# ODE stage: chunks in two groups, other shared loads, and matmuls of 28 columns of which 24 are zero

## What was changed

The chunks form two groups of two instead of three groups of one, two and one. BLOCKS has another order, with 10 shared loads instead of 14. The activations H1, H2, L1 and L2 get six further copies of their columns that are set to zero once and stay zero, and every matmul of the loop streams all seven copies, 28 columns, into 28 columns of PSUM. ScalarE, VectorE and the sums use the first four columns alone.

```diff
-    GROUPS = [(0,), (1, 2), (3,)]
+    GROUPS = [(0, 1), (2, 3)]
...
-    BLOCKS = [("w", 0, 2), ("h", 0, 3), ("w", 0, 0), ("w", 0, 1), ("w", 0, 3), ("h", 0, 2), ("l", 0, 2), ("hl", 0, 1),
-              ("w", 1, 0), ("w", 2, 0), ("w", 2, 3), ("hl", 0, 0), ("w", 3, 0), ("w", 3, 1), ("w", 2, 1), ("hl", 2, 0),
-              ("hl", 1, 1), ("hl", 1, 0), ("hl", 3, 0), ("w", 1, 1), ("hl", 2, 1), ("hl", 2, 2), ("hl", 3, 1), ("hl", 3, 2),
-              ("w", 3, 2), ("w", 2, 2), ("hl", 1, 2), ("l", 0, 3), ("w", 1, 2), ("w", 1, 3), ("hl", 3, 3), ("hl", 1, 3),
-              ("w", 3, 3), ("hl", 2, 3)]
+    PADS = 7
+    BLOCKS = [("w", 0, 2), ("w", 1, 1), ("w", 0, 0), ("h", 0, 1), ("w", 0, 1), ("w", 1, 0), ("w", 1, 2), ("w", 0, 3),
+              ("w", 1, 3), ("h", 0, 0), ("l", 0, 1), ("hl", 1, 0), ("hl", 0, 3), ("hl", 1, 1), ("h", 3, 1), ("h", 2, 0),
+              ("w", 3, 1), ("l", 0, 0), ("h", 3, 0), ("w", 3, 0), ("w", 2, 1), ("h", 2, 1), ("w", 2, 0), ("l", 3, 0),
+              ("l", 2, 0), ("l", 2, 1), ("l", 3, 1), ("w", 2, 3), ("w", 2, 2), ("hl", 2, 2), ("w", 3, 2), ("hl", 1, 2),
+              ("hl", 2, 3), ("hl", 3, 3), ("w", 3, 3), ("hl", 1, 3), ("hl", 3, 2), ("hl", 0, 2)]
...
-        H1, H2 = sb("H1", [P, NV, 2], F16), sb("H2", [P, NV, 2], F16)
+        H1, H2 = sb("H1", [P, PADS, NV, 2], F16), sb("H2", [P, PADS, NV, 2], F16)
...
-        L1, L2 = sb("L1", [P, NV, 2], F16), sb("L2", [P, NV, 2], F16)
+        L1, L2 = sb("L1", [P, PADS, NV, 2], F16), sb("L2", [P, PADS, NV, 2], F16)
...
+        wide = lambda x: x[:, 0:PADS * B].rearrange("p (a b) -> p a b", b=B)
...
-                ins = pe.matmul(out[:, m, 0:B], weights, x[:, columns, 0], start=False, stop=(left[m] == 0 and part != "hl"), skip_group_check=True)
+                ins = pe.matmul(wide(out[:, m]), weights, x[:, :, columns, 0], start=False, stop=(left[m] == 0 and part != "hl"), skip_group_check=True)
                 if part == "hl":
-                    ins = times_loaded(pe, out[:, m, 0:B], weights, L[:, columns, 0], left[m] == 0)
+                    ins = times_loaded(pe, wide(out[:, m]), weights, L[:, :, columns, 0], left[m] == 0)
```

More of the change, by code:

```diff
@@ L741, in flow @@
         wb3, hb = sb("wb3", [P, KH]), sb("hb", [P, NV])
-        r, y1, b2s, zero = sb("r", [P, 4, NV]), sb("y1", [P, NV]), sb("b2s", [P, NV]), sb("zero", [P, B], F16)
+        r, y1, b2s, zero = sb("r", [P, 4, NV]), sb("y1", [P, NV]), sb("b2s", [P, NV]), sb("zero", [P, PADS * B], F16)
         third, minus, twice, base = sb("third", [P, NV]), sb("minus", [P, NV]), sb("twice", [P, NV]), sb("base", [P, NV])
@@ L788, in _ @@
             sg.up(pool.memset(zero[:], 0.0), "zeros")
-            for x in (H1, H2):
-                sg.up(pool.memset(x[:, :, 1], 0.0), "zeros")
+            for x in (H1, H2, L1, L2):
+                sg.up(pool.memset(x[:], 0.0), "zeros")
             sg.up(pool.memset(h1[:, :, 1], -1.0), "zeros")
@@ L884, in _ @@
             sg.wait(pe, "rest", 2)
-            sg.wait(pe, "zeros", 1)
+            sg.wait(pe, "zeros", 5)
             for x in (p1, p2):
                 for m in range(KH):
-                    ins = pe.matmul(x[:, m, 0:B], W2[:, 0, m, 0:P], zero[:], start=True, stop=True)
+                    ins = pe.matmul(x[:, m, 0:PADS * B], W2[:, 0, m, 0:P], zero[:], start=True, stop=True)
                 sg.up(ins, "cleared")
@@ L926, in _ @@
                     sg.up(act.activation(split(q), full, ACT.Copy), "part")
-            sg.wait(act, "zeros", 3 + 1 + 4)
+            sg.wait(act, "zeros", 5 + 1 + 4)
             def steps(scale, factor):
@@ L936, in steps @@
                                 wait(act, "u1", G * (e - 1) + n + 1, w)
-                                for x in (H1, h1):
+                                for x in (H1[:, 0], h1):
                                     sg.up(act.activation(mb(cols(x[:, :, 0], q)), sums(p1[:, q[0]:q[-1] + 1]), ACT.Tanh, scale=factor[c]), "h1")
@@ L943, in steps @@
                                 wait(act, "u2", G * e + n + 1, w)
-                                for x in (H2[:, :, 0], h2[:, e, :, 0]):
+                                for x in (H2[:, 0, :, 0], h2[:, e, :, 0]):
                                     sg.up(act.activation(mb(cols(x, q)), sums(p2[:, q[0]:q[-1] + 1]), ACT.Tanh, scale=scale), "h2")
@@ L964, in _ @@
             sg.wait(dve, "v_ps", 1)
-            wide = lambda x: x.rearrange("p (m o) -> p m o", o=1).to_broadcast([P, KH, B])
+            spread = lambda x: x.rearrange("p (m o) -> p m o", o=1).to_broadcast([P, KH, B])
             sg.seq(dve, dve.tensor_copy(wb3[:], pv[:, NV:NV + KH]), "prep")
@@ L970, in _ @@
             sg.seq(dve, dve.tensor_scalar(b3dt[:], b3[:], DT, None, ALU.mult), "prep")
-            sg.seq(dve, dve.tensor_tensor(mb(y1[:]), mb(pv[:, 0:NV]), wide(b1[:]), ALU.add), "prep")
+            sg.seq(dve, dve.tensor_tensor(mb(y1[:]), mb(pv[:, 0:NV]), spread(b1[:]), ALU.add), "prep")
             sg.seq(dve, dve.tensor_reduce(wmax[:, 0:1], w2f[:].rearrange("p k n -> p (k n)"), AX.X, ALU.max, apply_absolute_value=True), "scales")
@@ L991, in _ @@
                 sg.seq(dve, dve.tensor_scalar(coefs[:, n:n + 1], py[:, 1:2], C / WMAX * c, None, ALU.mult), "scales")
-            sg.seq(dve, dve.tensor_scalar(mb(hb[:]), wide(wb3[:]), wup[:, 1:2], None, ALU.mult), "prep")
-            sg.seq(dve, dve.tensor_scalar(mb(b2s[:]), wide(b2[:]), wup[:, 0:1], None, ALU.mult), "prep")
+            sg.seq(dve, dve.tensor_scalar(mb(hb[:]), spread(wb3[:]), wup[:, 1:2], None, ALU.mult), "prep")
+            sg.seq(dve, dve.tensor_scalar(mb(b2s[:]), spread(b2[:]), wup[:, 0:1], None, ALU.mult), "prep")
             sg.wait(dve, "probe_ps", 1)
@@ L1007, in _ @@
             dve.tensor_copy(sums(p2), mb(b2s[:])).then_inc(sg.sem["ready"], 1)
-            sg.wait(dve, "zeros", 3 + 1 + 4)
+            sg.wait(dve, "zeros", 5 + 1 + 4)
             def low(H, h, L, layer, e, n, w):
                 wait(dve, f"h{layer}", 2 * (G * e + n + 1), w)
-                sg.up(dve.tensor_tensor_scan(flat(cols(L, GROUPS[n])), flat(cols(H, GROUPS[n])), flat(cols(h, GROUPS[n])), -1.0, ALU.mult, ALU.add), f"lo{layer}")
+                sg.up(dve.tensor_tensor_scan(flat(cols(L[:, 0], GROUPS[n])), flat(cols(H[:, 0], GROUPS[n])), flat(cols(h, GROUPS[n])), -1.0, ALU.mult, ALU.add), f"lo{layer}")
             with dve.Fori(0, STEPS // UN) as i:
```

## What the kernel has to compute

```python
def _mlp(y, W1, b1, W2, b2, W3, b3):
    h = jnp.tanh(y @ W1.T + b1)          # 128 -> 512
    h = jnp.tanh(h @ W2.T + b2)          # 512 -> 512
    return h @ W3.T + b3                 # 512 -> 128
def _rk4_step(y, dt, params):
    f = lambda z: _mlp(z, *params)
    k1 = f(y)
    k2 = f(y + dt / 2 * k1)
    k3 = f(y + dt / 2 * k2)
    k4 = f(y + dt * k3)
    return y + dt * (k1 + 2 * k2 + 2 * k3 + k4) / 6
y0 = x[:, 0]                             # 4 sequences
_, ys = jax.lax.scan(interval, y0, None, length=S - 1)   # S = 512
```

## Baseline

| what | before |
|---|---|
| time, median of 3 (us) | 7657.05 (7656.08 to 7659.73) |
| profiled execution, its time (us) | 7654.61 |
| profiled execution, its span (us) | 7652.8 |
| PE busy (us, share of the span) | 6975.1 (91%) |
| PE weight loads busy (us) | 6431.8 (84%) |
| VectorE busy (us) | 4228.9 (55%) |
| ScalarE busy (us) | 3810.8 (50%) |

### Its profile

How to read it: one execution, slowest core, us unless ns; L and a number is a source line. 1 busy time by engine, 2 the same in 40 slices (tenths; PEclk the granted TensorE clock), 3 DMA queues, 4 the chain that set the end, 5 groups by cost and what they waited for, 6 DMA issues and landing times. The chain is left out here.

```text
span 7652.8 us, 407459 instructions
## 1 busy us (share of the span) xinstructions
PE 6975.1 (91%) x201629; PEld 6431.8 (84%) x144393; DVE 4228.9 (55%) x21034; ACT 3810.8 (50%) x26434; POOL 1229.8 (16%) x5230
## 2 busy tenths in 40 slices
PE   8884999999999999999999999999999998638886
PEld 3221999999999999999999999999999997427774
DVE  5444555555555555555555555555555554448997
ACT  3331555445544554455445554455445543328886
POOL 1000222112211221222112221122112221010001
PEclk7785555555555555555555555555555555658897
DMA  1000000100010001000100001000100000012332
GB/s 49 1 20 30 4 4 4 43 5 4 4 43 5 4 4 43 5 4 4 43 5 4 4 4 43 5 4 4 43 5 4 4 23 5 0 53 111 121 123 81
DMA packets 45001, 186.93 MB, mean 24 GB/s; under 512 B 7155, under 2 KB 27318, under 8 KB 33030
## 3 DMA queue, kind: packets, MB, share of 16 engines
q1 hardware_dynamic: 38662, 145.18, 4.9%
q0 software_dynamic: 4480, 15.38, 0.6%
HBM read 122.93 MB, written 37.62 MB: 21 GB/s over the span
## 5 line engine op out<-in xcount | busy, mean ns | idle before, releaser
L851 PE MATMUL p<-H,W 128*128 128x4 f16 x130816 | 5594.8, 168 | 36.7 <-ACT h L938 20.3
L851 PEld LDWEIGHTS p<-H,W 128*128 128x128 f16 x130816 | 5577.0, 105 | 51.0 <-ACT h L938 17.3
L830 PE MATMUL p<-L,W 128*128 128x4 f16 x57232 | 5157.8, 164 | 17.7 <-issue 17.7
L1012 DVE TENSOR_TENSOR_SCAN L<-H,h 128x8 f16<-128x8 f16 x12264 | 2210.6, 181 | 2615.3 <-ACT h L938 1561.9
L938 ACT ACTIVATE H<-p 128x4 f16<-128x4 f32 x6132 | 1093.9, 179 | 1416.3 <-PE p L830 1193.9
L945 ACT ACTIVATE H<-p 128x4 f16<-128x4 f32 x6132 | 1087.6, 178 | 1401.4 <-DVE p L1024 892.9
L851 PE MATMUL p<-L,W 128*128 128x4 f16 x8176 | 1369.3, 167 | 14.5 <-issue 12.0
L938 ACT ACTIVATE h<-p 128x4 f32<-128x4 f32 x6132 | 1046.0, 171 | 4.8
L945 ACT ACTIVATE h<-p 128x4 f32<-128x4 f32 x6132 | 1044.7, 171 | 0.0
L851 PEld LDWEIGHTS p<-L,W 128*128 128x128 f16 x8176 | 850.4, 104 | 37.4 <-issue 30.8
L804 POOL TENSOR_TENSOR twice<-r 128x16 f32<-128x16 f32 x511 | 109.2, 214 | 2425.9 <-DVE r L1021 2425.9
(11 more groups left out here) (379 smaller groups left out, 4609.3 us busy)
## 6 DMA issues: line engine op xcount, KB each, us to landing
e_W<-w_scaled SPq DMA_DIRECT2D x23, 2304.0 KB
e_W<-w_scaled SPq DMA_DIRECT2D x23, 1152.0 KB, 5.2
raw_f<-in_spline SPq DMA_DIRECT2D x21, 1024.0 KB, 6.8
w_scaled<-raw_f SPq DMA_DIRECT2D x7, 2304.0 KB, 9.0
w_scaled<-raw_f SPq DMA_DIRECT2D x7, 1152.0 KB, 11.2
raw<-in_spline POOLq DMA_DIRECT2D x3, 1024.0 KB, 7.1
rows_in<-zeros POOLq DMA_DIRECT2D x4, 768.0 KB, 12.0
e_xs<-rows_in SPq DMA_DIRECT2D x12, 256.0 KB, 5.8
```

Source lines behind the costliest of these rows:

```text
L830: return pe.add_instruction(mybir.InstMatmult(name=nc.get_next_instruction_name(), engine=pe.engine, ins=[pe.lower_ap(x), pe.lower_ap(weig ...
L851: ins = pe.matmul(out[:, m, 0:B], weights, x[:, columns, 0], start=False, stop=(left[m] == 0 and part != "hl"), skip_group_check=True)
L1012: sg.up(dve.tensor_tensor_scan(flat(cols(L, GROUPS[n])), flat(cols(H, GROUPS[n])), flat(cols(h, GROUPS[n])), -1.0, ALU.mult, ALU.add), f"l ...
```

## Measured

The kernel now needs 3.7% less time.

| what | before | after |
|---|---|---|
| time, median (us) | 7656.57 (4 runs) | 7373.56 (7359.62 to 7378.55, 4 runs) |
| ratio, 95% interval | | 0.9627 (0.961 to 0.9643) |
| span of the profiled execution (us) | 7652.8 | 7376.7 |
| granted clock, mean of the span | 0.567 | 0.923 |
| PE busy (us, share) | 6975.1 (91%) | 6682.2 (91%) |

The account below looks back on a forecast made before the run. TensorE, with its loop through ScalarE and back, was taken as the bound: 1.20 us of matmuls plus 0.05 us of chain make 1.25 to 1.26 us per product, saving 0.11 us on 4088, 450 us: 7200 us, range 6850 to 7480.

Parts of the forecast that it names:

- stalls in which TensorE waits for the last chunk's tanh: Before w(3,0) PE skips about 0.03 us and the next four matmuls take 0.14 instead of 0.11; stalls total 0.09 us per product.
- a floor that a faster clock would lower from 27 to about 25 ns: Each matmul on TensorE pays a minimum spacing of 27 ns; at about 25 ns, 48 take 1.20 instead of 1.28 us.
- way to slower: TensorE's added columns lengthen each matmul instead of hiding and the clock stays: product 1.49 us, about 8150 us; slower 0.11.
- 31 ns per matmul: Cost of a 28-column TensorE matmul if columns add to the floor at the old clock: product 1.49 us.
- That the clock would rise: 28 columns keep TensorE's array streaming most of each slot instead of an eighth, so the clock rises from 0.50; 3 in 4.
- The stalls should nearly vanish: TensorE asks for the second group's tanh only at the 18th matmul, its low part at the 27th; 0.09 us nearly goes.
- 0.05 us of chain left in a product: Time per product kept beyond the 1.20 us of 48 matmuls, giving 1.25 to 1.26 us.
- the 1.20 us of the forecast: TensorE's 48 matmuls of a product if the floor falls to about 25 ns, an estimate, at a risen clock.
- The forecast's 7530 us: Kernel time if the clock stays old: 28 ns per matmul on TensorE, about 1.34 us per product.
- That loads overlap: TensorE's weight loads, raised from 34 to 38 per product, run beside the matmuls.

## Review

### Why the kernel became faster, and by less than forecast

**The main cause.** Two effects of about the same size add up. With the new groups and order alone, matmuls still 4 columns wide and the clock still 0.50, the kernel took 7489.18 us, 165 less than the kernel before beside it (7654.29). With the 28-column matmuls alone, in the old groups and order, the clock rose to 0.98 and it took 7524.05 us, 130 less. Together that would be 295; the change gave 283 (7656.57 to 7373.56).

**Why groups and order help.** The forecast saw stalls in which TensorE waits for the last chunk's tanh, and expected fewer. With the new groups and order alone that held: at the old clock, and with the same 26.7 ns between starts, what stalls add to a product fell from 87 to 44 ns, which is 176 us on 4088 products. Those at the third group's tanh and low part went with the third group. VectorE's seed of the next sums is not the cause, though the records name it for 203.5 of the 212.6 us of every 1000 in which ScalarE waits ahead of the first tanh of H2, one of the two hidden layers, before. For the other, H1, where it is not named, that wait is 211.0 us, and in both halves the tanh starts 261 ns after the matmul that ends its sums. What the order gives without the groups was not tried.

**Why a doubled clock gives so little.** The forecast took the cost of a matmul for a floor that a faster clock would lower from 27 to about 25 ns, and this held: starts are 26.7 ns apart at 0.50 and 25.0 at 0.98. With 48 columns instead of 28 the kernel took 7415.44 us in one run, 42 more; the twenty columns lengthen a single matmul by 9 ns, and had they added that to all 48 of a product, it would have been over 1700. The Trainium skill, TensorE: Matmul & The Clock Gate, section "Wait — 56ns, not 53.3ns?", puts the least distance between starts at about 25 ns however few the columns; the trace agrees with 25.0 ns at full clock. The forecast's way to slower, columns that add to the floor, did not come about; its 31 ns per matmul were too few for it, as 24 more columns at its own 3.3 ns for four are 20 ns on top of 27.

**That the clock would rise** was given 3 in 4, from the columns streamed, and it rose. Before, TensorE was 98% busy by the records with 4-column matmuls and stayed at 0.50 all through the stage.

**The step that failed** is "The stalls should nearly vanish", with 0.05 us of chain left in a product, a term that no row gave. 48 matmuls at 25 ns are the 1.20 us of the forecast, but a product takes 1.296: 0.09 us are left, as much as before. The excess of 0.04 us is 164 us on 4088 products, nearly all of the 174 by which the forecast missed; its range, 6850 to 7480 us, was wide enough to hold the miss. What is left is a loop of the first group: its sums end, tanh and scan run on ScalarE and VectorE, and only 20 of the 48 matmuls lie inside. The other 28 hide beside it, so a faster floor helps only the 20. TensorE waits for that group's tanh at the first matmul of a product, 62 ns behind the one ahead, and for its low part at l(0,1), 53 ns; the matmul behind each comes after 39 instead of 25. Leaving out four matmuls that run beside the loop gained nothing (7385.98 us), and leaving out four inside it as well saved 412 us (6973.88), 4 x 25 ns x 4088 being 409. The forecast's 7530 us, for 28 columns at the old clock, was met by no run, since the clock rose; with the new order and 4 columns at the old clock it was 7489.18.

**That loads overlap**, raised from 34 to 38 per product, held for these, with 25 ns between matmuls whether loaded or not, but is not a rule. With 48 loads the spacing was the same, yet the kernel took 7741.16 us in one run, as PE's stream paused, mostly at distances of 256 instructions or multiples. The Trainium skill, Runtime: NRT & Kernel Launch, section "Instruction fetch mechanics", says that instructions come in 16 KiB blocks of 256; the packets here have that size, 25.94 MB in 1583. Whether the delivery of blocks is the whole of the 368 us was not tried.

### What to carry to other kernels

Small matmuls that keep TensorE busy by the records can still run at half clock, as the 4-column ones did here. Zero columns brought it up at almost no cost, as they hide under the distance between starts, but what they give is bounded by how far that distance falls (26.7 to 25.0 ns here), not by the clock. Where products depend on each other, count the matmuls between the wait and the next release: only those inside the loop are worth a saving. When the records name an engine as the end of a wait, look for a like wait without it before taking it for the cause: here the wait was as long. Sharing a load can matter even where loads are hidden: ten loads more per product cost 368 us here, by way of pauses in PE's stream; that a shorter instruction stream is what helps was not tested by itself.

### What the runs showed of the hardware

- The distance between starts of small matmuls hardly follows the clock: 26.7 ns at 0.50 with 4 columns, 25.0 ns at 0.98 with 28 columns.
- ScalarE's first tanh of a product started 261 ns after the start of the matmul that ends its sums with 4 columns at 0.50, 271 with 28 columns at 0.98, and 280 with 48 at 0.99.
- PE's stream of loads and matmuls ran with few pauses at 86 instructions per 1.296 us, and with pauses at 96 per product: idle time that ended with nothing but issue went from 48 to 172 us between 1000 and 5900 us, and the kernel became 368 us slower. The granted clock fell to about 0.91 in that kernel.
